# Group sums of a fused attention and FFN kernel with both operands in fp16 instead of fp32r

### What is the reference?

```python
def attention(q, k, v):                      # q = layernorm(x), k = v = ctx; 16 batches of 256 x 512
    scaled = einsum('bsd,bse->bde', q, k) / sqrt(512)
    return einsum('bde,bse->bsd', softmax(scaled, axis=1), v)

def ffn(x, gate_up_packed, gate_up_scales, down_packed, down_scales):   # H = 512, I = 1408
    w_gu = dequant_fp4(gate_up_packed, gate_up_scales, 128)   # 4-bit codes times one scale per group of 128 inputs
    w_down = dequant_fp4(down_packed, down_scales, 128)
    gate, up = split(einsum('bsh,oh->bso', x, w_gu))
    y = einsum('bsi,hi->bsh', silu(gate) * up, w_down)
    return y / sqrt(mean(y * y, -1) + 1e-6)

x = x + attention(layernorm(x), ctx, ctx)
x = x + ffn(layernorm(x), ...)               # fp32 in, fp32 out
```

### What was edited?

The gate and up codes (gateupT, the stationary operand of the group sums) and the two parts of the transposed second layer norm (xT_hi, xT_lo, the moving operand) are stored as fp16. So that the low part stays in the range of fp16, the second layer norm is made 1024 times larger, by a variance made smaller by 1024 squared, and the gate and up scales are divided by 1024. The number of instructions, their order and their waits are the same.

```diff
+XN2_UNIT = 1024.0
...
-        gateupT = sb("gateupT", [P, G, 2, I], F32R)
+        gateupT = sb("gateupT", [P, G, 2, I], F16)
...
-        xT_hi = sb("xT_hi", [P, G, MACRO_ROWS], F32R)
-        xT_lo = sb("xT_lo", [P, G, MACRO_ROWS], F32R)
+        xT_hi = sb("xT_hi", [P, G, MACRO_ROWS], F16)
+        xT_lo = sb("xT_lo", [P, G, MACRO_ROWS], F16)
...
-                    nc.vector.tensor_tensor(xT_lo[:, k, :], turn_bank(a, k)[:, :], xT_hi[:, k, :].bitcast(F32),
+                    nc.vector.tensor_tensor(xT_lo[:, k, :], turn_bank(a, k)[:, :], xT_hi[:, k, :],
                                             ALU.subtract).then_inc(xT_lo_done, 1)
...
-                    last = nc.vector.tensor_scalar(gu_scale[:, :, k, :], turned[:, :, k, :], 0.5 if k else 1.0, None,
+                    last = nc.vector.tensor_scalar(gu_scale[:, :, k, :], turned[:, :, k, :], (0.5 if k else 1.0) / XN2_UNIT, None,
                                                    ALU.mult)
...
                 nc.scalar.activation(var2[:, J * b:J * b + J], mv2[:, J * b:J * b + J, 1], ACT.Copy,
-                                     bias=LN_EPS).then_inc(ln2_var, 1)
+                                     bias=LN_EPS / XN2_UNIT ** 2, scale=XN2_UNIT ** -2).then_inc(ln2_var, 1)
```

### Where does the old version spend its time?

How to read it: one execution, slowest core, us unless ns; L and a number is a source line. 1 busy time by engine, 2 the same in 40 slices (tenths; PEclk the granted TensorE clock), 3 DMA queues, 4 the chain that set the end, 5 groups by cost and what they waited for, 6 DMA issues and landing times.

```text
span 831.3 us, 11549 instructions
## 1 busy us (share of the span) xinstructions
PE 799.5 (96%) x3625; PEld 640.7 (77%) x3625; DVE 615.1 (74%) x1017; ACT 528.4 (64%) x1010; POOL 575.5 (69%) x456
## 2 busy tenths in 40 slices
PE   3869999999999999999999999999999999999997
PEld 2555888878888788887888788887888878887885
DVE  5488757887668867788677876688677886777764
ACT  3867756576565866577574875758664775646563
POOL 4856786487766876678764877669765786655665
PEclk9999999999999999999999999999999999999999
DMA  5012000202002110012001020021100220000201
GB/s 155 2 51 101 2 26 1 76 2 102 26 1 77 52 66 11 22 56 101 27 1 54 24 102 26 0 76 52 52 26 5 72 102 1 0 2 1 101 1 51
DMA packets 17670, 35.41 MB, mean 43 GB/s; under 512 B 3774, under 2 KB 4297, under 8 KB 16585
## 3 DMA queue, kind: packets, MB, share of 16 engines
q1 hardware_dynamic: 17609, 34.67, 11.5%
HBM read 17.89 MB, written 8.39 MB: 32 GB/s over the span
## 4 chain that ended last, share of the span: by engine, by line
PE 89%; DVE 4%; POOL 2%; ACT 2%; issue 2%; DMA 1%; POOLq 0%; SPq 0%; DVEq 0%; ACTq 0%
PE psG L431 18%; PE psG L432 18%; PE psD L347 9%; PE psD L349 9%; PE psD L348 9%; PE psA L347 6%; PE psA L349 6%; PE psA L348 6%; PE psG L413 2%; PE psA L385 1%; POOL xn_lo L1400 1%; DVE part_a L811 1%; DVE work L747 1%; PE psG L347 1%; PE psG L349 1%
## 5 line engine op out<-in xcount | busy, mean ns | idle before, releaser
L1423 POOL TENSOR_TENSOR gate_up<-part_a,part_b 128x512 f32<-128x512 f32 x176 | 248.7, 1413 | 170.6 <-DVE part_b L811 135.5
L431 PE MATMUL psG<-xT_hi,gateupT 128*128 128x512 f32 x704 | 280.7, 399 | 2.9 <-DVE part_a L811 0.8
L432 PE MATMUL psG<-xT_lo,gateupT 128*128 128x512 f32 x704 | 277.3, 394 | 0.0
L811 DVE SCALAR_TENSOR_TENSOR part_b<-psG,gu_scale,part_b 128x512 f32<-128x512 f32 x176 | 131.4, 747 | 77.7 <-ACT part_b L1171 68.2
L1171 ACT ACTIVATE part_a<-psG,gu_scale 128x512 f32<-128x512 f32 x176 | 120.5, 684 | 85.6 <-PE psG L432 74.9
L431 PEld LDWEIGHTS psG<-xT_hi,gateupT 128*128 128x128 f32 x704 | 132.2, 188 | 44.0 <-DVE part_a L811 9.0
L1171 ACT ACTIVATE part_b<-psG,gu_scale 128x512 f32<-128x512 f32 x176 | 119.9, 681 | 63.4 <-PE psG L432 63.2
L811 DVE SCALAR_TENSOR_TENSOR part_a<-psG,gu_scale,part_a 128x512 f32<-128x512 f32 x176 | 131.4, 747 | 33.2 <-ACT part_a L1171 18.1
L432 PEld LDWEIGHTS psG<-xT_lo,gateupT 128*128 128x128 f32 x704 | 132.3, 188 | 28.2
L1428 POOL TENSOR_TENSOR h_lo<-h,h_hi 128x512 fp32r<-128x512 f32 x88 | 114.1, 1296 | 39.6 <-ACT h_hi L1183 39.6
L347 PE MATMUL psD<-down_hi,h_hi 128*128 128x512 f32 x352 | 140.4, 399 | 0.6 <-POOL h_lo L1428 0.5
(11 more groups left out here) (103 smaller groups left out, 1120.0 us busy)
## 6 DMA issues: line engine op xcount, KB each, us to landing
x_sb<-in_x_dram SPq DMA_DIRECT2D x16, 512.0 KB, 3.3
ctx_sb<-in_ctx_dram SPq DMA_DIRECT2D x16, 512.0 KB, 4.1
x_cur<-x_new SPq DMA_DIRECT2D x8, 1024.0 KB, 4.5
out_dram<-x_cur SPq DMA_DIRECT2D x7, 1024.0 KB, 4.2
out_dram<-x_cur SPq DMA_DIRECT2D x4, 256.0 KB, 2.0
gu_words<-_ffn_gate_up_packed_dram SPq DMA_DIRECT2D x1, 704.0 KB, 7.7
dn_words<-n_L_ffn_down_packed_dram SPq DMA_DIRECT2D x1, 352.0 KB, 5.1
gu_scale_rows<-_ffn_gate_up_scales_dram SPq DMA_DIRECT2D x1, 22.0 KB
```

Of the source, the lines that this page charges most:

```text
L431: nc.tensor.matmul(sum_bank(m, t, n)[:, :], w, xT_hi[:, g, :], start=True, stop=False)
L432: nc.tensor.matmul(sum_bank(m, t, n)[:, :], w, xT_lo[:, g, :], start=False, stop=True).then_inc(group_sums, 1)
L811: nc.vector.scalar_tensor_tensor(out=part, in0=sum_bank(m, t, n)[:, :], scalar=gu_scale[:, g, k, t:t + 1], in1=part, op0=ALU.mult, op1=ALU ...
L1423: nc.gpsimd.tensor_tensor(gate_up[:, k, :], part_a[:, k, :], part_b[:, k, :], ALU.add).then_inc(gate_up_done, 1)
```

### How long did it take before?

| what | before |
|---|---|
| time, median of 3 runs | 833.08 us (832.94 to 834.15) |
| profiled execution: own time | 833.08 us |
| profiled execution: span in the trace | 831.3 us |
| mean granted TensorE clock | 0.995 |
| TensorE busy | 799.5 us (96%) |
| VectorE busy | 615.1 us (74%) |
| GpSimd busy | 575.5 us (69%) |
| ScalarE busy | 528.4 us (64%) |
| share of the chain of waits: TensorE | 89% |

### What happened to the run time?

The edit saved 1.6% of the run time.

| what | before | after |
|---|---|---|
| time, median | 833.01 us (832.61 to 834.15) | 819.52 us (819.19 to 820.94) |
| ratio after / before, 95% interval | | 0.9839 (0.9822 to 0.9856) |
| span in the trace | 831.3 us | 817.8 us |
| TensorE busy | 799.5 us | 782.0 us |
| mean granted TensorE clock | 0.995 | 0.997 |

The account below looks back on a forecast made before the run. The prediction took TensorE to bound the kernel from the second macro on. From 833 us it took 19 us for closer group-sum matmul starts and added 3 us for PSUM bank waits: 817 us, range 811 to 830 us.

Parts of the forecast that it names:

- TensorE is the bound from the second macro on: Over one macro, TensorE is busy 97.86 of 98 us, VectorE 74.39, GpSimd 70.62; so distance between matmul starts counts.
- The pace of fp16 at 512 columns: Group-sum matmuls: starts every 0.2155 us, 13.5 ns earlier than in fp32r; over 1408 matmuls 19 us less.
- Where the 15 ns come from: If from the next matmul's 188 ns weight load, the last fp16 matmul before fp32r keeps them; gain about 14 us.
- What changing between the types costs: Between fp16 and fp32r matmuls on TensorE: no cost in the sum; 0.32 us seen was read as an unhidden weight load.
- the strongest way to slower: Type changes on TensorE cost 0.09 us each, some 43 per macro, 8 macros: 31 us more, 845 us; slower had chance 0.10.
- 3 us for more waits on PSUM banks: Successive group sums reach their PSUM bank waits earlier, so part of the waiting shows on TensorE: 3 us back.
- 19 less 3: Whole kernel: 19 us gained by faster group-sum matmul starts, 3 us given back to PSUM bank waits.

### Why was the prediction right?

The direction, the size and the range were right: 817 us predicted, 819.5 us measured. The main cause of the faster time is the pace of TensorE, which sets the end: with 512 columns an fp16 matmul starts the next one after 216 ns where an fp32r one took 231. The 1408 matmuls of the group sums save 21 us by it, of which some 6 us go back at the changes between the types and about 2 us otherwise. That the forecast came as close as 2.5 us is partly luck: its gain was 2 us too small and what it took off 4 to 5 us too small. The steps in turn:

- **TensorE is the bound from the second macro on.** Right. The other engines did the same work as before (VectorE 615.1 us in both), TensorE stayed busy 97.78 of 98 us, and the span fell by 13.5 us.
- **The pace of fp16 at 512 columns, taken from the 55 ns of short fp16 matmuls as columns plus 2 ns.** Right within 1 ns: 215.5 forecast, 216 measured. The page "TensorE: Matmul & The Clock Gate" of the Trainium skill, section "Back-to-back issue gap", gives N/2.4 + 2.5 ns for a single gap at 2.4 GHz, which is 216 at 512 columns; the trace agrees for fp16 and not for fp32r, which has 231. The same section gives about 131 ns at 512 columns for a stream of loads and matmuls, and the traces here disagree: such a stream has 216 ns in fp16.
- **Where the 15 ns come from.** The prediction left open that they hang on the 188 ns weight load of the next matmul, so that the last fp16 matmul before an fp32r one would not gain. They don't. Beside the last fp16 matmul of a run runs the 188 ns load of the fp32r matmul behind it, and from its start to the second fp32r matmul are 448 ns, which is 216 + 231 and not 231 + 231. And in the kernel before with only 64 stationary columns in the group sums (half of gate and up left out) the load fell to 134 ns and the time to 830.4 us from 833.6, 2 ns a matmul. That leaves the fp32r matmul itself, its stream or its pass through the array. Which of the two is not shown, as a matmul with one operand in each type was not tried.
- **What changing between the types costs.** This was the step that was off. The sum had nothing for it, and the strongest way to slower had 0.09 us for each of 43 changes a macro, 31 us. There are 43 runs (fp16 matmuls in a row) in each inner macro and 328 in all, and going in and out again costs about 17 ns, all of it on the way in (7 ns before the first fp16 matmul starts, 10 before the second). With only the low pass in fp16 (the low term itself left out), 704 single fp16 matmuls among fp32r ones, the kernel took 833.3 us, as before, so that there each round trip costs what an fp16 matmul saves. Over 328 runs 17 ns are 5.6 us, the largest part of what the forecast left out. The prediction took the 0.32 us between the first two fp32r matmuls behind 53 ns fp16 ones for a weight load that such a short matmul can't hide, and put no price on a change for 512 columns. For full tiles that held: the fp32r load begins with the last fp16 matmul (both at 396.43) and costs nothing. That the short matmul was the reason is not shown, since with fp16 tiles of 64 columns the same place had 0.34 us behind 512-column matmuls.
- **3 us for more waits on PSUM banks.** The kind was right. TensorE's waits after, for the first line of the group sums (us in total, times, longest):

```profile
PE psG L432 <- DVE part_a L812: 3.5, 13, 0.6
...
PE psG L432 <- DVE part_b L812: 1.1, 3, 0.5
...
PE psG L432 <- ACT part_a L1172: 0.3, 1, 0.3
```

These are 4.9 us against 1.2 before. How much of the 3.7 us more lengthened the span is not shown.

The sum as measured: 1408 x 15 ns = 21 us, less 328 x 17 ns = 6 us, are 15.5 us, and 13.5 were measured. The 2 us between them are a remainder that the waits are large enough to explain. A macro in the middle, where TensorE waits only 0.2 us for banks, comes out by itself: 176 x 15 ns less 43 x 17 ns less 0.2 us are 1.7 us, and it took 95.6 us instead of 97.3. The forecast had 19 less 3. Its gain was 2 us too small (it took 0.229 us for the fp32r pace, where the median is 0.231), and it had no price for the changes, so the two errors partly cancelled.

Nearly the same prices hold for the larger dose. With the down product in fp16 as well, 2464 matmuls and 148 runs make 37 - 3 = 34 us, and 31 were measured (802.7 us from 833.6). TensorE's waits at the group sums were 4.4 us there against 1.2, about as much more as is missing; that they are the missing time is not shown.

### What carries over to other kernels?

Where TensorE sets the end and splits into high and low parts keep the accuracy, fp16 terms save 6.5% of each 512-column matmul over fp32r (216 against 231 ns), if the values can be scaled into the range of fp16. Count the runs as well as the matmuls: one fp16 matmul alone between fp32r ones gained nothing (833.3 us against 833.6), so change whole neighbouring products together. Reordering the work so that the types come in long runs should do the same, but was not tried. Read the pace from the distance of starts in a steady stretch: the busy share stayed at 96%, and durations mislead beside a change of type, where that of the first fp32r matmul grew from 399 to 518 ns while the pace did not suffer.

### What did the runs show of the hardware that was not expected?

- The load of the first fp16 tile after an fp32r matmul is not made ahead: it begins 230 ns after the start of that matmul instead of with it. The other way, the fp32r load does begin with the last fp16 matmul. The way in costs 17 ns by the distances of the starts (238 instead of 231 and 226 instead of 216), the way out nothing (448 ns where the two paces add up to 447); by whole runs of 2, 4 and 6 matmuls it is 20, 18 and 12 ns.
- With fp16 tiles of 64 columns instead of 128, neither load is made ahead, and a run costs about 300 ns more than with full tiles (1642 against 1343 ns for a run of 4): 914.9 us for the kernel, in a single run, instead of 819.5. Half the stationary columns made it 12% slower. In fp32r the same halving gave 830.4 us, also in a single run, against 833.6.
- The fp16 load of 64 columns took longer than that of 128 (110 against 97 ns). The page "TensorE: Matmul & The Clock Gate", section "Weight-path perf modes — Fast Weight Load (FWL) and DoubleRow", of the Trainium skill says that the fast load is used for a tile of 128 columns that is not FP32, and these two durations fit that. That this way of loading is also what keeps the changes cheap is not shown: no run changed it without changing the width.
